# Second half of a tile in another order: gate projection ahead of the W product, third convolution behind it, output projection later, layer norm later

## The edit

Four lists of steps are put in another order; no step is added, removed or altered. On TensorE the second half of the gate projection (`u_z`) stands ahead of both `pe_PW`, the third convolution behind them, the fourth qkv projection behind the first `pe_PS`, NT ahead of the output projection, and the two halves of the output projection behind the second `pe_PS` and the second `pe_KU`. VectorE's list and the order of the bank units follow. On ScalarE the layer norm `a_ln` goes from behind the second qkv eviction to behind the eviction of NT.

```diff
     def unit_order(t):
...
-               ("conv", t, 2), ("z", t + 3, 1), ("qkv", t, 3), ("OUT", t - 1, 0), ("NT", t + 1, 0), ("OUT", t - 1, 1),
+               ("z", t + 3, 1), ("conv", t, 2), ("qkv", t, 3), ("NT", t + 1, 0), ("OUT", t - 1, 0), ("OUT", t - 1, 1),
                ("st", t, 0), ("conv", t, 3), ("kvv", t + 1, 0)]
...
         pe_round(e, t, 6, 1)
+        u_z(e, t + 3, 1)
+        pe_PW(e, t, 0)
+        pe_PW(e, t, 1)
         u_conv(e, t, 2)
-        pe_PW(e, t, 0)
-        u_z(e, t + 3, 1)
-        pe_PW(e, t, 1)
+        pe_PS(e, t, 0)
         u_qkv(e, t, 3)
-        pe_PS(e, t, 0)
-        u_OUT(e, t - 1, 0)
         pe_KU(e, t, 0)
         u_NT(e, t + 1)
         pe_PS(e, t, 1)
+        u_OUT(e, t - 1, 0)
+        pe_KU(e, t, 1)
         u_OUT(e, t - 1, 1)
-        pe_KU(e, t, 1)
         u_st(e, t)
...
         v_U(e, t, 0)
-        v_OUT(e, t - 1, 0)
         v_S(e, t, 0)
-        v_bn(e, t - 1, 0)
         v_U(e, t, 1)
         v_t1(e, t)
+        v_OUT(e, t - 1, 0)
+        v_S(e, t, 1)
         v_OUT(e, t - 1, 1)
-        v_S(e, t, 1)
+        v_bn(e, t - 1, 0)
         v_bn(e, t - 1, 1)
...
         a_qkv(e, t, 1)
-        a_ln(e, t - 2)
         a_round(e, t, 4, 0)
...
         a_ba(e, t)
-        a_conv(e, t, 2)
         a_z(e, t + 3, 1)
         a_P(e, t)
+        a_conv(e, t, 2)
         a_qkv(e, t, 3)
         a_NT(e, t + 1)
+        a_ln(e, t - 2)
         a_st(e, t)
```

## The computation

```python
def _forward(h, W_qkv, conv_w, W_z, W_b, W_a, dt_bias, A_log, norm_weight, W_out):
    mixed = silu(causal_depthwise_conv4(h @ W_qkv.T, conv_w))
    z = h @ W_z.T
    beta = sigmoid(h @ W_b.T)
    g = -exp(A_log) * softplus(h @ W_a.T + dt_bias)
    q, k, v = split(mixed)                    # 8 key heads of 64, repeated to 16; q scaled
    def step(S, q_t, k_t, v_t, g_t, b_t):     # scan over the sequence
        S = S * exp(g_t)
        delta = (v_t - S^T k_t) * b_t
        S = S + outer(k_t, delta)
        return S, S^T q_t
    o = rmsnorm_per_head(scan(step) * silu(z)) * norm_weight
    return o @ W_out.T
x = layernorm(x + attention(x))
gate = silu(bitlinear(x, w_gate)); up = bitlinear(x, w_up)   # activations 8 bit, weights ternary
x = layernorm(x + bitlinear(gate * up, w_down))
```

## Where the time went without the edit

| | |
|---|---|
| time, median of 3 runs | 3244.44 us (lowest 3241.32) |
| the profiled execution's own time | 3262.76 us |
| span of its slowest core (3) | 3261.2 us |
| busy: TensorE, VectorE, ScalarE, GpSimd | 84%, 56%, 43%, 23% |
| granted TensorE clock of that core, mean | 0.916 |
| tile loop (attention) | from about 145 to 1400 us, 32 tiles |
| ternary weights | about 1400 to 1850 us |
| feed-forward | about 1850 us to the end |

### One profiled run, no edit

How to read it: one execution, slowest core, us unless ns; L and a number is a source line. 1 busy time by engine, 2 the same in 40 slices (tenths; PEclk the granted TensorE clock), 3 DMA queues, 4 the chain that set the end, 5 groups by cost and what they waited for, 6 DMA issues and landing times.

```text
span 3261.2 us, 81240 instructions; the slowest of 8 cores (3222.1 to 3261.2 us)
## 1 busy us (share of the span) xinstructions
PE 2734.4 (84%) x31946; PEld 1633.6 (50%) x31946; DVE 1818.2 (56%) x2923; ACT 1402.0 (43%) x1762; POOL 751.2 (23%) x761
## 2 busy tenths in 40 slices
PE   4888898889889988640044799999999999999998
PEld 3666666666666666420044444444444444444443
DVE  2267777777777777740089545445454444544443
ACT  2555555555555555314545333333333333333322
POOL 3355555555555555520000000000000000000000
PEclk8999999999999999765556899999999999999988
DMA  8111111111111111108988000000000000000000
GB/s 125 30 39 48 48 48 48 48 48 48 47 48 48 48 44 35 34 29 290 339 306 301 27 27 20 23 24 27 27 27 27 27 20 20 27 26 27 26 14 20
DMA packets 131935, 206.72 MB, mean 63 GB/s; under 512 B 88528, under 2 KB 88528, under 8 KB 129520
## 3 DMA queue, kind: packets, MB, share of 16 engines
q1 hardware_dynamic: 122304, 184.68, 17.5%
q0 software_dynamic: 9264, 16.85, 3.6%
HBM read 167.95 MB, written 33.55 MB: 62 GB/s over the span
## 4 chain that ended last, share of the span: by engine, by line
PE 66%; DVE 10%; DMA 7%; SPq 7%; issue 4%; ACT 3%; POOL 2%; DVEq 0%; ACTq 0%; POOLq 0%
PE Fp L1062 14%; PE Fp L1044 14%; PE Fp L1051 14%; SPq L458 6%; PE Gp L702 4%; PE Gp L830 4%; DVE wtn L1320 3%; PE Fp L864 3%; PE Gp L717 3%; POOL rsm L616 2%; PE Gp L768 2%; DMA hnfm<-hn 2%; PE Gp L728 2%; PE Gp L1032 2%; DVE wlo L1315 2%
## 5 line engine op out<-in xcount | busy, mean ns | idle before, releaser
L1044 PE MATMUL Fp<-wg,xqfm 128*128 128x512 fp8e4 x2048 | 494.7, 385 | 1.3 <-ACT xqfm L1600 1.3
L1051 PE MATMUL Fp<-wu,xqfm 128*128 128x512 fp8e4 x2048 | 493.4, 385 | 0.0
L1062 PE MATMUL Fp<-wd,hqfm 128*128 128x512 fp8e4 x2048 | 456.5, 385 | 0.0
L1615 ACT ACTIVATE sil<-Fp,xsc 128x512 f32<-128x512 f32 x256 | 175.9, 687 | 580.3 <-PE Fp L1044 580.3
L671 POOL TENSOR_TENSOR lnv<-lnv,mhalf 128x1 f32<-128x1 f32 x32 | 17.6, 549 | 1766.5 <-DVE lnv L1390 1766.5
L1350 DVE SCALAR_TENSOR_TENSOR h<-Fp,xsc,sil 128x512 f32<-128x512 f32 x256 | 192.0, 750 | 389.8 <-PE Fp L1051 379.0
L1051 PEld LDWEIGHTS Fp<-wu,xqfm 128*128 128x128 bf16 x2048 | 202.6, 99 | 249.1 <-issue 30.6
L1062 PEld LDWEIGHTS Fp<-wd,hqfm 128*128 128x128 bf16 x2048 | 202.5, 99 | 248.5 <-issue 30.3
L1044 PEld LDWEIGHTS Fp<-wg,xqfm 128*128 128x128 bf16 x2048 | 196.2, 99 | 213.2 <-issue 28.4
L702 PE MATMUL Gp<-xfm,wqkvT 128*128 128x256 bf16 x2048 | 252.0, 277 | 22.3 <-ACT qkvs L1453 15.7
L702 PEld LDWEIGHTS Gp<-xfm,wqkvT 128*128 128x128 bf16 x2048 | 194.2, 99 | 54.6 <-issue 26.7
(11 more groups left out here) (209 smaller groups left out, 4482.2 us busy)
## 6 DMA issues: line engine op xcount, KB each, us to landing
wst<-wg SPq DMA_DIRECT2D x16, 2048.0 KB, 14.4
wst<-wu SPq DMA_DIRECT2D x16, 2048.0 KB, 12.6
wst<-wd SPq DMA_DIRECT2D x16, 2048.0 KB, 12.5
x1t<-x SPq DMA_DIRECT2D x32, 512.0 KB, 4.0
x1s<-x1t SPq DMA_DIRECT2D x32, 512.0 KB, 2.6
x1g<-x1s SPq DMA_DIRECT2D x32, 512.0 KB, 3.2
out<-ot SPq DMA_DIRECT2D x32, 512.0 KB, 2.6
xbst<-x POOLq DMA_DIRECT2D x32, 256.0 KB, 4.2
```

Of the source, the lines that this page charges most:

```text
L1044: r = e.matmul(psg, lhsT=xqfm[:, xb + ic * 128: xb + (ic + 1) * 128], rhs=wg8[:, ic * INNER + cc * 512: ic * INNER + (cc + 1) * 512], star ...
L1051: r = e.matmul(psu, lhsT=xqfm[:, xb + ic * 128: xb + (ic + 1) * 128], rhs=wu8[:, ic * INNER + cc * 512: ic * INNER + (cc + 1) * 512], star ...
L1062: r = e.matmul(psolA if oc == 0 else psolB, lhsT=hqfm[:, kk * 128:(kk + 1) * 128], rhs=wd8[:, kk * 1024 + oc * 512: kk * 1024 + (oc + 1) * ...
L1615: e.activation(out=sil[:, (cc % 2) * 512:(cc % 2) * 512 + 512], in_=psg, func=AF.Silu, scale=xsc[:, 4 + 2 * (t % 2):5 + 2 * (t % 2)]).then ...
```

## A guess before measuring

TensorE was taken to bound the tile loop, busy 757 of 846 us. 3244 us before, plus 480 of stalls and 70 of lower clock, gave 3794; predicted 3790 us, range 3700 to 3890, slower at 0.95.

## Measured

New time over old: 1.1531, so slower.

The changed kernel takes 3734.88 us (median of 4 runs) against 3242.88 us before, measured beside it: a ratio of 1.1531 (95% interval 1.1491 to 1.1572), some 490 us slower.

What follows compares the result with a forecast made beforehand.

Steps and rivals of the forecast that it cites:

- The wait per tile: TensorE at the output projection: transposes queued behind the late norm's store and load let it start at 758.3, some 16 us idle.
- The forecast for all: Tile loop: about 30 tiles have both steps, each with a 16 us stall of TensorE, 480 us.
- TensorE's arrival at the projection: TensorE in the tile read: it reaches the output projection at about 742.1 us.
- The start of that eviction: ScalarE, eviction of NT: starts about 741.2 instead of 742.58, as the output projection (1.89 us) no longer stands ahead.
- The lower clock behind the wait: TensorE after each stall: some of the 7 us of work behind runs slowly, 2 to 3 us a tile, 70 us.
- the new order on TensorE: TensorE's tile loop: about neutral, as the output projection sheds its wait (0.20 us) but the W products wait longer.
- The part on the W products: TensorE: the two W products, now back to back, wait longer for the last solve round; no size given.
- The other side: SyncE's queue: transposes don't wait behind the store; about 0.9 us shed in 32 tiles, 3215 us; faster 0.02, within 2% 0.03.

Runs made afterwards that it cites:

- the norm half way: Changed kernel with the layer norm moved to behind the last eviction of the solve rounds, ahead of the ba step on ScalarE: 3452.59 us (one run).

## Afterwards

### Why the prediction was right

Predicted were 3790 us (3700 to 3890), since a late norm would hold up the DMA queue of SyncE; measured were 3735 us, and the mechanism is the one forecast. The main cause is the move of the layer norm on ScalarE to behind the eviction of NT. SyncE's list has the store of the normed rows, then a load that waits for that store, then the eight transposes that the output projection reads; a late norm holds up the transposes (18.9 us after their own data was there, in the tile shown), and TensorE, whose list has the output projection next, stands still for some 15 us in each tile. With the norm alone put back the kernel took 3213 us; with the norm alone moved in the kernel before it took 3736 us; with the norm late but the transposes ahead of the store in the queue it took 3216 us; the kernel before takes 3243 us.

- The wait per tile was forecast at 16 us, by adding up norm, store, load and transposes from the tile before the change. The tile shown has 15.3 us. The forecast for all, 30 x 16 = 480 us, is to be set beside 457 us: TensorE waits 480.9 us for the transposes in the changed kernel, and 24.0 us, once at the end of the loop, with the norm put back. Most of the difference lies in the transposes: 11.06 us from the first issue to the start of the projection, where 11.76 were taken over from a tile of the kernel before. The rest is TensorE's arrival at the projection, 1.17 us after the start of the eviction of NT where 0.9 were reckoned. The start of that eviction, put at 741.2 us, doesn't follow from the reason given (742.58 less the 1.89 us of the output projection is 740.7); it moves the time at which the norm ends but not the wait.
- The lower clock behind the wait was forecast at 70 us, as an estimate with little behind it; that it came so near, 67 us, is partly luck. The output projection is busy 184.2 us, against 125.5 with the norm put back: 59 us, and some 8 us more in the KU product between its halves (47.3 against 39.7 us). The granted clock was 0.53 in the wait and 0.58 in the 7 us of work behind it, then 1.00. The Trainium skill's page "TensorE: Matmul & The Clock Gate", section "Loop structure matters more than you think", says that a long wait for a DMA between matmuls lets TensorE go cold; the trace agrees, with matmuls of 525 ns on the mean in place of 390.
- The step that was mis-sized is the new order on TensorE, called about neutral. With the norm put back it saves 30 us (3212.87 against 3242.61). The part on the W products was right: their wait for the last solve round grew from 30.3 to 42.3 us. But the wait for `hnfm`, which the transposes fill, fell from 47.5 to 24.0 and the waits ahead of the convolutions from 23.7 to 10.8 us; the gate projection fell from 133.0 to 122.6 us of busy time, while the convolutions rose from 136.3 to 141.4. In the two profiled executions such gains and losses come to 23.7 us (the feed-forward begins at 1798.8 us instead of 1822.5); the account of the 30 us isn't complete.
- So the sum is 3243 - 30 + 457 + 59 + 8 = 3737 us, beside 3735 measured. An agreement to 2 us is luck, as the profiled execution itself took 3751. That the terms are nearly complete is shown by core 0 of the same two executions: its wait grows by 462.7 us, its output projection by 56.8 and its KU product by 7.3, together 526.8 us, where its spans differ by 527.9 (3733.3 against 3205.4). Of the 59 us by which the forecast sum of 3794 was too high, the order on TensorE is 30, the wait 23 and the clock 3.
- The other side, that the transposes don't wait behind the store, was given 3215 us. Where the queue's list was changed so that this holds, the kernel took 3216 us: the rival is false for the order as it stands, and its price came out, in part by luck. It was to come from 0.9 us of shed waits in each of 32 tiles, 29 us, but those for `hnfm` come to 22.4 us in all, as 25.1 of their 47.5 us are a single wait at the end of the loop that stays.
- The Trainium skill's page "DMA: Bandwidth & Descriptors", section "Two DMAs through the same engine are not ordered", advises making the issuing engine wait for the first DMA's semaphore before it issues the dependent one. The kernel does that with the store and the load; the trace shows the price, that all behind the wait in the same list is held up too: the transposes stood behind the 2.71 us from store to load, and behind the store's wait for the norm.

### What to carry to other kernels

A step moved later on an engine with time to spare is free only if nothing with an earlier deadline waits behind its consumer. So follow each moved step's semaphore into every in-order list, the DMA queue's above all, and see what stands behind the wait: here transposes without any slack, for which TensorE already waited 0.2 us in the tile of the kernel before that was read. If the late step is wanted, put the urgent transfers ahead of it in the list; and count beside the wait itself the work behind it at the lower clock.

### What the runs showed of the hardware

The price of the lower clock hardly depended on how long TensorE stood still. With the norm half way, the eight matmuls of the first half of the output projection took 3.57 us behind a wait of 4.26 us and behind one of 6.47, as they did behind 15.32 us in the changed kernel; at the full clock eight take 1.90. The second half took 1.90 and 2.19 us there, and 2.72 in the tile shown of the changed kernel. In both kernels only the work right behind a wait ran slowly, some 4 to 7 us of it, and then the granted clock was 1.00 again. So thirty waits of some 5 us lost about as much to the clock as thirty of 15: 60 and 67 us over the loop. In the kernel before, behind its fifteen waits for the transposes between 300 and 1200 us (2.0 us the longest), no matmul of the output projection took more than 390 ns; in the changed kernel half of them took 607 ns or more.
